# Issuing the query weights' transfers from ScalarE's queue, beside the first token quarter on SyncE's

**Trace summary.** How to read it: one execution, slowest core, us unless ns; L and a number is a source line. 1 busy time by engine, 2 the same in 40 slices (tenths; PEclk the granted TensorE clock), 3 DMA queues, 4 the chain that set the end, 5 groups by cost and what they waited for, 6 DMA issues and landing times.

```text
span 336.1 us, 3939 instructions; the slowest of 8 cores (328.9 to 336.1 us)
## 1 busy us (share of the span) xinstructions
PE 305.3 (91%) x1484; PEld 198.3 (59%) x1484; DVE 228.1 (68%) x305; ACT 169.6 (50%) x245; POOL 162.9 (48%) x101
## 2 busy tenths in 40 slices
PE   6879999979992999999999984999999999999991
PEld 5734454544541588445455441588888778788870
DVE  0799896985356879368779867769647679632233
ACT  1449766353454470126455353585459869444430
POOL 1060849479941100655778741845904555992000
PEclk9999999997996899999999999899999999999998
DMA  6999200000002400600000510060000000033007
GB/s 153 292 323 320 111 0 2 3 0 0 2 0 47 140 0 2 164 26 2 0 2 0 126 61 2 1 250 2 0 0 0 3 0 0 2 125 125 3 0 250
DMA packets 9171, 21.31 MB, mean 63 GB/s; under 512 B 960, under 2 KB 3136, under 8 KB 8768
## 3 DMA queue, kind: packets, MB, share of 16 engines
q1 hardware_dynamic: 9152, 21.05, 20.0%
HBM read 16.86 MB, written 4.19 MB: 63 GB/s over the span
## 4 chain that ended last, share of the span: by engine, by line
PE 65%; DVE 14%; ACT 6%; DMA 5%; POOL 4%; issue 3%; DVEq 1%; ACTq 0%
PE ring L93 19%; PE ring L95 18%; PE ring L94 18%; DMA fc_staged<-in_fc_rows 3%; DVE w L956 3%; DMA tokens<-in_x 2%; DVE wq_lo L862 2%; PE qv_bank L95 2%; PE qv_bank L93 2%; PE qv_bank L94 2%; POOL xn_lo L456 1%; PE norm_bank L1286 1%; DVE k_max L909 1%; PE norm_bank L93 1%; PE norm_bank L95 1%
## 5 line engine op out<-in xcount | busy, mean ns | idle before, releaser
L93 PE MATMUL ring<-wq_hi,xn_hi 128*128 128x512 f16 x120 | 45.5, 379 | 1.6 <-DVE wq_lo L862 0.8
L95 PE MATMUL ring<-wq_hi,xn_lo 128*128 128x512 f16 x120 | 45.5, 379 | 0.0
L94 PE MATMUL ring<-wq_lo,xn_hi 128*128 128x512 f16 x120 | 45.5, 379 | 0.0
L1017 DVE TENSOR_TENSOR h_lo<-ring,h_hi 128x512 fp32r<-128x512 f32 x32 | 21.8, 689 | 33.3 <-PE qv_bank L95 20.9
L694 ACT ACTIVATE ring<-ring,fc1b 128x512 f32<-128x512 f32 x32 | 21.1, 659 | 33.0 <-PE ring L95 32.9
L93 PE MATMUL ring<-xn_hi,wq_hi 128*128 128x512 f16 x64 | 26.7, 417 | 11.2 <-ACT e_tmp L629 11.2
L437 POOL TENSOR_TENSOR vn_lo<-vn,vn_hi 128x512 f16<-128x512 f32 x16 | 20.6, 1289 | 24.5 <-ACT vn_hi L567 24.3
L644 ACT ACTIVATE ring<-ring,weight_scales 128x512 f32<-128x512 f32 x16 | 10.5, 657 | 43.1 <-DVE ring L925 43.1
L432 POOL TENSOR_TENSOR ek_lo<-e_tmp,ek_hi 128x1024 fp32r<-128x1024 f32 x6 | 14.8, 2460 | 26.1 <-ACT ek_hi L567 26.1
L94 PE MATMUL ring<-xn_lo,wq_hi 128*128 128x512 f16 x64 | 26.4, 412 | 0.0
L95 PE MATMUL ring<-xn_hi,wq_lo 128*128 128x512 f16 x64 | 26.2, 409 | 0.0
(11 more groups left out here) (205 smaller groups left out, 789.0 us busy)
## 6 DMA issues: line engine op xcount, KB each, us to landing
fc_staged<-in_fc_rows SPq DMA_DIRECT2D x4, 1536.0 KB, 11.2
out_dram<-tokens SPq DMA_DIRECT2D x8, 512.0 KB, 3.3
tokens<-in_x SPq DMA_DIRECT2D x4, 512.0 KB, 12.4
tokens<-in_x SPq DMA_DIRECT2D x1, 2048.0 KB, 18.8
w<-in_fc_t SPq DMA_DIRECT2D x1, 2048.0 KB, 8.5
staged<-in_wqkv_t SPq DMA_DIRECT2D x2, 512.0 KB, 9.2
staged_v<-in_wqkv_t SPq DMA_DIRECT2D x1, 1024.0 KB, 11.5
staged<-in_wqkv_t SPq DMA_DIRECT2D x1, 1024.0 KB, 14.9
```

The costliest lines, as they stand in the source:

```text
L93: nc.tensor.matmul(out, a_hi, b_hi, start=start, stop=False, skip_group_check=skip)
L94: nc.tensor.matmul(out, a_hi, b_lo, start=False, stop=False, skip_group_check=skip)
L95: return nc.tensor.matmul(out, a_lo, b_hi, start=False, stop=stop, skip_group_check=skip)
L1017: tt(h_lo[:, i % RING, :], hbank[i % RING], h_hi[:, i % RING, :].bitcast(F32), ALU.subtract).then_inc(h_lo_r.sem, 1)
```

**Old kernel.**

| | us |
|---|---|
| time, median of 3 (lowest to highest) | 336.53 (335.77 to 336.55) |
| the profiled execution | 337.91 |
| its span, slowest of the 8 cores | 336.1 |
| spans of the cores | 328.9 to 336.1 |
| TensorE matmuls busy | 305.3 (91%) |
| VectorE busy | 228.1 (68%) |
| ScalarE busy | 169.6 (50%) |
| GpSimd busy | 162.9 (48%) |

**Task.**

```python
# x: (16, 512, 32, 32), float32
x = x + conv_ref(ln_c(x), w_qkv, w_proj, b_proj)
t = to_tokens(x)                                  # (16, 1024, 512)
t = t + ffn_ref(ln_t(t), fc1_w, fc1_b, fc2_w, fc2_b)

def conv_ref(x, w_qkv, w_proj, b_proj):           # linear attention, 8 heads
    q, k, v = split(einsum('dc,bcn->bdn', w_qkv, x.reshape(b, c, n)), 3, axis=1)
    k = softmax(k, axis=-1); q = softmax(q, axis=-2)
    qv = einsum('bhct,bhdt->bhcd', q, v)
    out = einsum('bhcd,bhdn->bhcn', qv, k).reshape(b, c, n)
    return einsum('dc,bcn->bdn', w_proj, out) + b_proj[None, :, None]

def ffn_ref(x, ...):   # one Haar step, two dense layers on the low band, Haar back
    ll, lh, hl, hh = haar_dwt2(x)
    h = gelu(einsum('bfc,hc->bfh', interp(ll), fc1_w) + fc1_b)
    return haar_idwt2(einsum('bfh,oh->bfo', h, fc2_w) + fc2_b, lh, hl, hh)
```

**Modification.** ScalarE issues the two transfers of the query weights, as the first thing it does, ahead of its table load. SyncE's queue keeps everything else in its old order, so that the identity follows token quarter 0. The bytes, the destinations and the semaphores' waiters are the same.

```diff
         @block.sync
         def _(sp):
-            def load_weights(part, k=None):
-                col, js = slice(COLUMN[part], COLUMN[part] + C), slice(0, J) if k is None else rows(k)
-                sp.dma_start(stage[part][:, js, :], wqkv_dram[:, js, col]).then_inc(wq2_in if k else w_in[part], 16)
+            def load_weights(part):
+                col = slice(COLUMN[part], COLUMN[part] + C)
+                sp.dma_start(stage[part], wqkv_dram[:, :, col]).then_inc(w_in[part], 16)
...
             load_first(0)
-            for k in range(2):
-                load_weights(Q_PART, k)
             sp.dma_start(ident[:, :], ident_dram).then_inc(ident_in, 16)
             load_weights(V_PART)
             for q in range(1, FIRST):
                 load_first(q)
...
         @block.scalar
         def _(act):
+            for k in range(2):
+                act.dma_start(stage[Q_PART][:, rows(k), :],
+                              wqkv_dram[:, rows(k), COLUMN[Q_PART]:COLUMN[Q_PART] + C]).then_inc((w_in[Q_PART], wq2_in)[k], 16)
             nc.scalar.preload_act_table_set("natural_log_exp_and_others")
             act.wait_ge(consts, 4)
```

**Effect.** Change in run time: +1.2%.

The change made the kernel slower: the ratio of its time to that of the kernel before is 1.0125, 95% interval 1.0088 to 1.0161, which on 336.54 us is about 340.7 us. The runs that enter the ratio took 339.68, 340.67 and 341.84 us. In the other three runs of the changed kernel one die ran at a lower clock, as it did in nearly all runs on the chip of the last two experiments; such runs take no part in any ratio here.

What follows compares the result with a forecast made beforehand. It took the kernel to be bound by token quarter 0's landing: 2.4 us later by byte sharing (up to 4.2 by packets), less perhaps 1 us, about 1.8 us net, nearly all reaching the end; 338.2 us, range 335.9 to 340.5.

Steps and rivals of the forecast that it cites:

- nothing was to be gained: Query weights at VectorE's reductions: issued about 0.7 us sooner, no gain, since they are already there when VectorE is free.
- a delay of quarter 0 passes to the end: Start of the chain of waits: quarter 0 about 1.8 us later, nearly all of it in the end.
- quarter 0 about 1.8 us later: Landing of quarter 0's transfer: the net delay after sharing between two queues and fuller early slices.
- the sharing: Quarter 0 beside the query weights on two queues: 2.4 us later if even by bytes, up to 4.2 by packets.
- share by bytes: Quarter 0's transfer: ends once 1.05 MB have moved, at about 7.7 us, 2.4 us later.
- two queues might fill the early slices better: Early transfer slices: two queues together may raise the rate, giving back perhaps 1 us.
- bound by packets: Quarter 0's transfer: sharing by packets, 1 KB against 2 KB, would cost up to 4.2 us.
- The strongest way to the other side: Quarter 0 keeps its landing, sooner later transfers thin out early waits: about 335.3 us; faster by over 0.3% given 0.16.

Runs made afterwards that it cites:

- the last two experiments: The changed kernel rerun without edit, and the changed kernel with the query weights in one transfer of 512 rows on ScalarE's queue; no ratio for either.

**Why the prediction was right on the side and wrong on the size.**

**The main cause.** The kernel became slower (ratio 1.0125) because the first quarter of the tokens (quarter 0), whose arrival starts everything, lands later when the query weights come on a second queue at the same time. On the mean of the eight cores it lands 9.09 us after its issue instead of 5.60, and TensorE's sum of it over the channels (the channel sum) starts at 9.87 us instead of 6.93. With the weights issued 0.8 us later from the same ScalarE queue it starts at 6.97 us; with the weights back in SyncE's queue and only the identity moved ahead of them it starts at 6.25 us and the kernel is as fast as before (ratio 1.0001).

**Right: nothing was to be gained.** The prediction said that earlier weights buy nothing, since VectorE reduces them right after the centring without a wait. In the changed kernel too the reductions run without a wait, 2.34 us, directly behind VectorE's centring of quarter 0.

**Right: a delay of quarter 0 passes to the end.** The unbroken stretch of matrix products on TensorE (the products) starts 3.05 us later and the mean span of the cores is 3.04 us longer. On a second chip, at a granted clock of 0.93, this held only in part: with quarter 0 on ScalarE's queue and the weights on SyncE's the products start 3.8 us later than with the identity's place changed alone (32.97 against 29.15 us), and the mean span is 2.3 us longer (342.53 against 340.27 us, nine runs each). What gives the rest back there is not shown.

**Wrong: the sum, "quarter 0 about 1.8 us later".** The landing moved by 3.5 us on the mean (9.09 less 5.60), the channel sum by 2.9 (9.87 less 6.93), and on each profile's slowest core the landing moved by 4.3 us (11.20 less 6.89). The prediction read the landing on that slowest core alone; on four cores the quarter had landed after 3.9 to 4.4 us, and there the matmuls on constants hid the first part of the delay. The step that failed is the sharing: the prediction let both queues begin together, share by bytes (2.4 us later), and took about 1 us off because two queues might fill the early slices better. In fact the two did not begin together. Of SyncE's packets 498 had run on core 1 by 4 us before, and one after; the first weight half, 256 rows against quarter 0's 512, went ahead. It was not the queue that decided: with quarter 0 on ScalarE's queue and the weights on SyncE's the weights again went first, and with the weights as one transfer of 512 rows quarter 0 went first, landed 7.44 us after its issue, and its sum began at 8.27 us. By that run an estimated 1.6 us of the 3.5 are the late start, for which the prediction had no term, and 1.8 the sharing. Nor were the slices fuller: on core 1 both queues together had moved 1.16 MB by 8 us (0.33, 0.44 and 0.39), and the one queue before 1.24 MB (255, 193 and 174 GB/s over three stretches of 2 us). The prediction's bound by packets, up to 4.2 us, came near the slowest core's 4.3 by luck: it too let both begin together, and from 4 to 6 us the two queues moved 0.22 and 0.21 MB, even shares in bytes.

**Missing: the clock.** The prediction had no term for TensorE. TensorE's matmuls on constants end between 5.7 and 6.6 us. Before, they led to within 1.8 us of the channel sum on six cores; on the other two TensorE idled for about 2.3 us, and the sum took 3.60 and 3.67 us even then. After, TensorE stood still for 5.70 us on the slowest core, the granted clock was at 0.50 when quarter 0 landed, and the channel sum took 3.78 us, against 1.99 on the slowest core before; on the eight cores it took 2.67 to 3.78. On the mean of the cores the way from the sum's start to the centring grew from 2.45 to 3.40 us, 0.95 us. With WARM_UP raised from 11 to 23, so that the matmuls on constants ended at 8.4 us or later, the sum took at most 1.99 us on six cores of eight; against the kernel with quarter 0 on ScalarE's queue and the weights on SyncE's, where the sum starts at the same time, that brought the centring 1.25 us ahead, the products 0.8, and nothing that could be resolved at the end. On three cores the longer run ended only after quarter 0 had landed and held the sum back.

**Also missing: 0.84 us given back.** GpSimd's additions on the later quarters do not wait for quarter 0, so VectorE's delayed instructions met fewer of them. On the slowest cores VectorE's two low-part subtractions took 2.91 us before and 1.28 us after; on the mean of the eight cores the VectorE instructions that can run beside the additions took 6.81 us before and 6.07 after, 0.74 of the 0.84. So the terms are 2.94 for the later start of the channel sum, plus 0.95 up to the centring, which is where the clock acts, less 0.84, which is 3.05 us.

**The strongest way to the other side** was that the second queue only fills gaps and quarter 0 keeps its landing. No core showed that: all eight landings were later, 7.7 to 11.2 us after the issue instead of 3.9 to 7.4. What remains is the difference between 3.05 us on the mean of the cores and the 4.2 us by which the slowest core's time grew (the ratio 1.0125 on 336.54 us): the profiled execution of the kernel before was 1.4 us above its own median, which would account for most of it, but whether its landings were late too was not measured.

**Why the weights belong behind quarter 0 in the same queue.** With the weights on ScalarE's queue but issued 0.8 us later, at 1.50 us where one queue issues them at 1.44, quarter 0 landed as before, and the kernel still took 1.0045 times as long (1.0008 to 1.0082). There VectorE waited 0.36 and 1.03 us for the weight halves on core 1, and the weights' maxima were combined at 14.37 us on the mean against 12.97 in the kernel before and 12.66 with only the identity moved. In one queue the value weights stand behind the query weights; in two they compete with them. The order of a single queue was the kernel's schedule of what is needed first.

**What to carry to other kernels.**

When the engines that move data are already busy (on core 1 of the kernel before for 0.88 of the time or more from 2 us on), a second queue adds no priority to anything: it takes away the order that the first one kept. Put on it only what is not needed before the transfer that starts the chain, and look at the packets by queue in the first microseconds, not at the issue times, to see who goes first. If the start of the chain moves, check whether matmuls that were sized to keep the clock up still reach it; here longer ones brought the centring 1.25 us forward and nothing that was resolved at the end.

**What the runs showed of the hardware.**

Two transfers issued within 0.01 us of each other on the two queues did not begin together: the one whose first transfer had 256 rows began by 2.0 to 2.5 us, the one with 512 rows 1.5 to 3 us behind it, with either on either queue; with 512 rows on both, SyncE's began first, by 2.5 or 3.0 us. The Trainium skill, page "DMA: Bandwidth & Descriptors", section "Issuing engines are not separate DMA queues", says that issuing from several engines saves only issue time. Here it saved that (the later quarters are issued from 2.98 us instead of 4.20 us on core 0) and cost 3.5 us at the transfer that mattered (mean of the cores).

On the slowest core of the changed kernel TensorE stood still from 6.28 us, and the clock was still 1.00 in the stretch from 6 to 8 us, 0.81 from 8 to 10 and 0.50 from 10 to 12.
